# The first load of the query weights on ScalarE's queue or on SyncE's

**Profile.** The page is one execution under the profiler, slowest core; times in us unless marked ns, Lnnn a source line. Parts: engine busy times, 40 slices in busy tenths (PEclk is TensorE's granted clock), DMA queues, the critical chain, the costliest instruction groups (busy, mean ns, idle before and its releaser), DMA issues.

```text
span 685.3 us, 13940 instructions
## 1 busy us (share of the span) xinstructions
PE 643.4 (94%) x4856; PEld 418.3 (61%) x4856; DVE 583.9 (85%) x1055; ACT 526.2 (77%) x1460; POOL 512.7 (75%) x653
## 2 busy tenths in 40 slices
PE   7988998798999999999999999999999999899986
PEld 7656875465665676666655676556665666555532
DVE  6597878978888988899788988989799789999893
ACT  2488778656888878867998678868888679998773
POOL 3396985579776878868777797768777776889975
PEclk9999999999999999999999999999999999999999
DMA  8991110433223333432135332351333330344335
GB/s 290 381 369 55 54 54 9 100 85 70 61 50 117 75 85 70 120 97 38 48 69 132 84 86 69 56 129 34 83 70 70 70 70 9 78 88 92 76 74 151
DMA packets 109285, 65.38 MB, mean 95 GB/s; under 512 B 90855, under 2 KB 90855, under 8 KB 108575
## 3 DMA queue, kind: packets, MB, share of 16 engines
q1 hardware_dynamic: 108159, 64.49, 36.4%
q10 hardware_dynamic: 1056, 0.00, 0.1%
HBM read 35.12 MB, written 8.39 MB: 63 GB/s over the span
## 4 chain that ended last, share of the span: by engine, by line
PE 41%; DVE 23%; POOL 15%; ACT 10%; issue 7%; DMA 3%; SPq 1%; POOLq 0%; DVEq 0%; ACTq 0%
PE ps_a L513 14%; PE ps_z L617 6%; PE ps_y L640 5%; DVE yw L1355 4%; ACT prob L984 3%; PE ps_t L576 3%; PE ps_a L545 3%; PE ps_a L588 3%; POOL prob L1880 3%; DVE hid L1377 2%; POOL hid L1891 2%; DVE hs L1386 2%; DVE ps_s L1327 2%; DVE yq L1358 2%; DVE nmax L1330 2%
## 5 line engine op out<-in xcount | busy, mean ns | idle before, releaser
L1880 POOL TENSOR_TENSOR prob<-prob,pinv 128x480 f32<-128x480 f32 x128 | 126.6, 992 | 93.8 <-DVE pinv L1335 93.4
L984 ACT ACTIVATE prob<-ps_s,nmax 128x120 f32<-128x120 f32 x512 | 179.5, 384 | 20.2 <-DVE nmax L1330 19.0
L617 PE MATMUL ps_z<-w1T,q_xT 128*128 128x512 bf16 x476 | 122.5, 380 | 4.6 <-DMA q_xT<-q_x 2.5
L984 ACT ACTIVATION_READ_ACCUMULATOR prob<-ps_s,nmax 128x1 f32 x512 | 117.5, 229 | 0.0
L640 PE MATMUL ps_y<-w2T,q_hT 128*128 128x512 bf16 x448 | 105.8, 379 | 1.4 <-DMA q_hT<-q_h 1.3
L1377 DVE SCALAR_TENSOR_TENSOR hid<-ps_z,y_deq,b_row 128x512 f32<-128x512 f32 x116 | 86.1, 742 | 20.0 <-PE ps_z L617 19.1
L1327 DVE COPY_PREDICATED_SCALAR ps_s<-hidden_key,masked_c 128x480 f32 x128 | 89.8, 702 | 2.6 <-PE ps_s L566 2.6
L956 ACT COPY probT<-ps_t 120x512 f32<-120x512 f32 x128 | 78.6, 614 | 15.2 <-PE ps_t L576 10.4
L1330 DVE TENSOR_REDUCE nmax<-ps_s 128x4 f32<-128x480 f32 x128 | 84.1, 657 | 4.4
L576 PE MATMUL ps_t<-ident,prob 128*120 128x128 f32 x512 | 78.0, 275 | 4.5 <-POOL prob L1880 2.8
L640 PEld LDWEIGHTS ps_y<-w2T,q_hT 128*128 128x128 bf16 x448 | 42.7, 98 | 56.9 <-issue 10.4
(11 more groups left out here) (193 smaller groups left out, 1403.2 us busy)
## 6 DMA issues: line engine op xcount, KB each, us to landing
x<-in_x_dram SPq DMA_DIRECT2D x32, 256.0 KB, 2.7
out_dram<-x SPq DMA_DIRECT2D x32, 256.0 KB, 3.0
xn<-in_x_dram SPq DMA_DIRECT2D x7, 1024.0 KB, 5.7
hid<-in_L_ffn_w_dram SPq DMA_DIRECT2D x4, 1024.0 KB, 10.7
w2T<-in_L_ffn_w_dram SPq DMA_DIRECT2D x2, 1024.0 KB, 12.5
ctx_k<-in_ctx_dram SPq DMA_DIRECT2D x8, 240.0 KB, 3.8
ctx_k<-in_mask_Bx1xSxS_ik_dram SPq DMA_DIRECT2D x7, 240.0 KB, 3.0
xn<-in_x_dram SPq DMA_DIRECT2D x4, 256.0 KB, 4.8
```

The costliest lines, as they stand in the source:

```text
L617: last = nc.tensor.matmul(bank[:], q_xT[:, k % 3, i], w1T[:, i, c * CH:(c + 1) * CH], start=(i == 0), stop=(i == KD - 1))
L984: last = nc.scalar.activation(prob[:, n % 3, g * S2:(g + 1) * S2], ps_s[n % HG][:, g * S2:(g + 1) * S2], ACT.Exp, bias=nmax[:, n % 4, g:g ...
L1880: gp.tensor_tensor(pr, pr, pinv[:, n % 4].unsqueeze(2).to_broadcast([P, HG, S2]), ALU.mult).then_inc(s["prob_ready"], 1)
```

**Old kernel.**

- time, median of 3 runs: 690.85 us (689.67 to 691.13)
- the profiled execution's own time: 687.14 us
- its span: 685.3 us
- PE busy: 643.4 us (94%)
- DVE busy: 583.9 us (85%)
- ACT busy: 526.2 us (77%)
- POOL busy: 512.7 us (75%)
- packets of SyncE's queue: 108159, 64.49 MB
- packets of ScalarE's queue: 1056, 0.00 MB
- granted TensorE clock: full in all slices

**Reference program.**

```python
def _L0_xattn_ref(q, k, v, mask, ...):      # q = layernorm(x), k = v = context (120 rows)
    Q = proj(q, wq, bq); K = proj(k, wk, bk); V = proj(v, wv, bv)      # 16 heads of 32
    scores = jnp.einsum('bhqd,bhkd->bhqk', Q, K) / jnp.sqrt(jnp.float32(D_K))
    scores = jnp.where(mask == 0, jnp.float32(1e-09), scores)
    x = jnp.einsum('bhqk,bhkd->bhqd', jax.nn.softmax(scores, axis=-1), V)
    return x.transpose(0, 2, 1, 3).reshape(b, s, D_MODEL) @ wo + bo
...
def bitlinear(x, w, b):                     # w in {-1, 0, 1} times mean(abs(w)); x in 8 bits a row
    return jnp.einsum('bsd,fd->bsf', act_quant(rmsnorm(x)), weight_quant(w)) + b
...
x = x + _L0_xattn_ref(_layernorm(x), ctx, ctx, mask, ...)
x = x + _L0_ffn_ref(_layernorm(x), w1, b1, w2, b2)      # bitlinear 512->2048, gelu, bitlinear 2048->512
```

**Modification.** The load of wq into `stage` is taken out of SyncE's list, where it stood behind the four tiles of x and the context, and put at the head of ScalarE's list, ahead of the two bias columns. The semaphore, the destination and all other work stay.

```diff
@@ SyncE
             for t in range(T):
                 sp.dma_start(xn[:, t], xt_v[0, t]).then_inc(s[f"first{t}_in"], 16)
             sp.dma_start(ctx_s, ctx_in[0]).then_inc(s["ctx_in"], 16)
-            sp.dma_start(stage.rearrange("p (k n) -> p k n", k=KD), wq.rearrange("(k p) n -> p k n", p=P)
-                         ).then_inc(s["wq_in"], 16)
             sp.dma_start(wk_s[:], wk.rearrange("(k p) n -> p k n", p=P)).then_inc(s["wk_in"], 16)
             sp.dma_start(mask0_in, mask_v[0]).then_inc(s["mask_in"], 16)
@@ ScalarE
+            act.dma_start(stage.rearrange("p (k n) -> p k n", k=KD), wq.rearrange("(k p) n -> p k n", p=P)
+                          ).then_inc(s["wq_in"], 16)
             for v, dst in ((bq, bq_col), (bk, bk_col)):
                 act.dma_start(dst[:], v.rearrange("(g p) -> p g", p=P), allow_slow_non_contiguous=True
                               ).then_inc(s["bias_col_in"], 16)
```

**Predicted.** Bound: the start-up chain from x's last tile through DVE to xnT_l, then PE and POOL's rounding. Overlapping delays of x and biases end xnT_l 1.5 to 3 us later; plus 2 us gives 692.8 us, range 690.2 to 695.5.

**Effect.** Change in run time: +0.65%.

Over 20 executions the changed kernel took 694.0 us (median, 690.89 to 699.63), the kernel before 690.26 us (687.34 to 694.35, 20 executions). The ratio is 1.0065, with a 95% interval of 1.0049 to 1.0082: slower by 0.65%, or 4.5 us. The two medians alone are 3.7 us apart.

A forecast was written before the change was run, and what follows sets the result against it.

The forecast's parts named there:

- two delays that it priced: Start-up: x shares the engines with wq, biases queue behind it; overlapping, they end xnT_l 1.5 to 3 us later.
- The transfers are full, another queue adds no bandwidth: First 28 us: 16 DMA engines busy from 4 us at 286, later 398 GB/s; another queue only changes who waits.
- x lands at 9.5 to 10, not at 7.94: Start of the chain: x shares the engines with 1 MB that stood behind it, landing some 2 us later.
- that term: DVE's bq_col operation, 1.78 us in the chain, should be some 0.2 us; gain 0.7 us at best.
- The bias columns come at 13 to 15 and hold DVE: ScalarE's queue: tiny bias loads now behind the weights; bq_col, needed ahead of xnT_l, may come at 13 to 15.
- The cast may also hit DVE's scaling: Start-up: POOL's earlier cast of the query weights may disturb DVE's scaling of x; no size given.
- Nothing behind takes this up: After xnT_l no slack absorbs the delay: PE busy 13.33 of 14 us, then POOL's rounding 24.44 of 26.

The follow-up runs named there:

- PE kept busy: The changed kernel with 64 and 32 idle transposes in the start-up in place of 40 and 12: 695.58 us, ratio 1.0081 to the kernel before.
- both edits: The changed kernel with POOL's cast held until DVE has scaled, and 64 and 22 idle transposes: 693.68 us, ratio 1.0065 to the kernel before.

**Why the prediction was right in direction and range, and short in size.**

The prediction said that the kernel would become slower by 2 us, to 692.8 us, in a range of 690.2 to 695.5. Measured were 694.0 us, slower by 4.5 us (0.65%, interval 0.49 to 0.82%). Direction and range hold, in part by luck: of the two delays that it priced, a late x and late bias columns, only the first costs anything, and by itself it costs some 0.6 us. Most of the loss came from a third delay, which it named and did not price.

The main cause of the outcome is that the early weights let POOL's cast of wq run at the same time as DVE's scaling of x. One scaling of 128x512 took 2.20 us, while the kernel before has 0.52 to 0.55 us, in both traces of the changed kernel. With the cast held back until the scaling was done, all else as changed, the kernel took 690.28 us against 689.56 us of the kernel before: 0.08% slower (-0.04 to +0.21%) in place of 0.65%. With the same cast on ScalarE, just as early, the scaling took 0.5 us a tile again and the kernel was 0.37% slower (0.18 to 0.56%), against 0.84% (0.59 to 1.10%) of the changed kernel on the same chip. The Trainium skill (SBUF — State Buffer, section "Who interferes with whom") has a rule for this: VectorE's two-port modes, which `tensor_scalar` can enter if its operands allow it, and any GpSimd instruction exclude each other for a whole instruction, while ScalarE waits for no one. The traces don't show the mode of an operation, but the durations agree with that rule: 1.66 us were added to one tile beside a cast of 1.89 us on POOL, and none beside a cast of 1.90 us on ScalarE.

Two marks serve below: the operation that forms the mean of w1, which begins at 27.79 us in the kernel before, and the first attention product, which begins at 62.16. Point by point:

- "The transfers are full, another queue adds no bandwidth": right in sum. The engines are at a share of 1.00 or more from 4 us on, and from 2 to 16 us they moved 4.7 MB instead of 4.5. But what moved first changed: from 4 to 6 us the rate was 374 GB/s instead of 286, as 608 tiny packets of the bias columns, which ran there in the kernel before, came later.
- "x lands at 9.5 to 10, not at 7.94": right, 9.59 us, though not by its working: 1 MB more takes 2.6 to 3.7 us at the 398 and 286 GB/s that it named, and x came 1.65 us later. Nor did x and wq share evenly: from 4 to 6 us ScalarE's queue moved 0.72 MB and SyncE's 0.03. With wq issued only after x, x landed at 8.02 us. The lateness costs little: in the run with the cast held back, x landed near 9.3 us and the kernel was 0.6 us slower. The time that x lost was paid with the bq_col operation, which took 1.86 us before and 0.17 us there, as the cast no longer stood in its way. The prediction had that term too.
- "The bias columns come at 13 to 15 and hold DVE": the first half is right, bk_col landed at 13.3 us, 11.5 us after its issue. The second is wrong: behind the late x DVE waited for it 0.20 us with the cast held back, 0.30 us with the cast on ScalarE, and in the changed kernel not at all, as the scaling ended later still, at 14.94.
- "The cast may also hit DVE's scaling": this is the step that failed. It was named as a chance and left out of the sum, though the profile before had its price: the bq_col operation of four columns was held for 1.86 us by the same cast, and the cast could now start right behind the factors that release the scaling. It added 1.66 us ahead of everything else on the path. In the trace of the changed kernel without a fall of the clock in the start-up, the mean of w1 begins 2.59 us after the kernel before; with the cast held back 0.83, with the cast on ScalarE 0.64. The differences, 1.76 and 1.95 us, are the collision and 0.1 to 0.3 us by which x was ready sooner.
- "Nothing behind takes this up": right. At the third store of an output tile (186 us) the changed kernel was still 1.75 us behind the kernel with the cast held back. The prediction had no term for TensorE's clock. In both traces of the changed kernel it fell for some 3 us, from about 59.1 and 57.6 us, and the lag behind the kernel before grew by 1.1 us up to the first attention product, from 4.10 to 5.17 and from 2.59 to 3.67. With the cast held back or on ScalarE there is no fall there, and the lag is still 0.7 and 0.6 us at that product; but it is 1.7 and 1.1 us at the first store (145 us). So this fall is no lasting part of the difference.

The executions whose mean granted clock was 1.000 leave the clock out. Three of the changed kernel took 690.89, 691.72 and 691.75 us, three with the cast held back 688.75, 689.14 and 689.95, two with the cast on ScalarE 689.61 and 689.67, four of the kernel before (measured beside the latter) 687.88 to 688.46 us. So by the means the change costs 3.4 us, and some 2 of them go with the collision. This is rough, as the four kernels were not all measured side by side, and the kernel before had medians of 690.26, 689.56 and 689.4 us beside them. That the late x has the rest, about 1.3 us, is argued and not shown; the start-up shows 0.6 to 0.8. What lies between 3.4 us and the 4.5 us of the ratio goes with a lower clock in more of the executions. That the collision brings such falls on is not shown either. Open is also why a longer run of idle transposes in the start-up, added to the held cast, took the time from 690.28 to 693.68 us: it shows that a time of this kernel can move by 3 us without any collision, and so the times alone would be weak evidence for one. What carries the cause are the durations of the scaling and the distance at the marks, with the times of two different edits behind them.

**What to carry to other kernels.**

Where a load comes earlier, ask first which instruction it sets free and what runs beside that: an operation released at the same moment as another, on an engine that can't work beside it, turns slack into a wait. A short operation with a long duration in the profile (1.86 us for four columns) shows such a pair and its price. Hold the early one back with a semaphore, or put it on an engine that doesn't get in the way; in this case the first took away nearly all of the loss (0.08% left of 0.65%), the second about half of it (0.37% left of 0.84%).

**What the runs showed of the hardware.**

- The record of DVE's blocked scaling begins at 12.28 us, ahead of POOL's cast at 12.31, and yet DVE waits for the whole cast. In the second trace it is 12.08 and 12.11. The order of the records' starts doesn't say who comes first. The Trainium skill (SBUF — State Buffer, section "Who interferes with whom") says that the one that issues first holds the shared ports; by that rule the cast was first at the ports in both traces, which the records can't show.
- It goes the other way too. In the kernel before, the cast began at 11.33 us, while DVE's last scaling still ran, and took 2.06 us; in the other kernels it took 1.89 or 1.90 us.
- Two queues need not share evenly. With 1 MB issued on ScalarE's queue at the very start, at 0.73 us, that queue moved 0.72 MB and SyncE's 0.03 between 4 and 6 us, and the second of the four tiles of x, on SyncE's queue, landed at 7.7 us instead of 5.6. The 1 MB took 6.8 us to land. The same load issued at 8 us beside a full queue of SyncE took 10.04 us, moved next to nothing for 4 us, and then went at an equal rate.
- The same stretch of waits is followed by a fall of the clock in some traces and not in others. PE waits 1.46 us for the last rounding of a weight piece in the changed kernel and in those with the cast held back, PE kept busy, or both (1.47 us with the cast on ScalarE, 1.34 us in the kernel before). Where the wait ended at 57.34, 55.85 or 55.95 us (the changed kernel twice, and with PE kept busy) the clock fell at about 59, 58 and 58 us; where it ended at 54.08, 53.96, 54.48 or 53.34 us (cast held back, cast on ScalarE, both edits, the kernel before) it stayed at 1.00. The Trainium skill (TensorE: Matmul & The Clock Gate, section "What's actually happening") says of the gate that "the default state is throttled, and activity releases the throttle"; the traces agree in that the falls come behind stretches with idle time, and each is over after PE has been busy again for some us (from 59.1 to 62.5 us in the first trace).
- A granted clock of 1.00 in the first rows need not be the clock. The first idle transposes, from 1.8 to 3.9 us, take 421 ns each, while the rows say 1.00. At 6.3 to 7.3 us they take 272 ns, and behind 11.6 us, in the stretch at 0.50, again 421 ns (median). So the kernels seem to start at the lower level; it is read from the durations.
- The moment at which they become faster differs between executions: the first 40 idle transposes took 7.14 us in the kernel before and 6.02 and 6.95 us in the two traces of the changed one. So PE's idle time ahead of the context differs (2.83 and 1.96 us in the latter two), and only the longer one was followed by a fall.
